# Reciprocal roots and mask casts on ScalarE, and new orders on all five engines

**Profile.** One profiled execution on the slowest core, in us unless ns is written; L12 is line 12 of the kernel. 1 busy time (PEld: TensorE's weight loads), 2 busy tenths in 40 slices (PEclk: granted clock), 3 DMA queues, 4 the chain that ended last, 5 costly groups with the idle time before them and its releaser, 6 DMA issues.

```text
span 149.7 us, 3458 instructions; the slowest of 8 cores (143.6 to 149.7 us)
## 1 busy us (share of the span) xinstructions
PE 115.0 (77%) x953; PEld 92.4 (62%) x953; DVE 104.6 (70%) x319; ACT 63.2 (42%) x147; POOL 83.7 (56%) x112
## 2 busy tenths in 40 slices
PE   0596555983998998899979999999987948986000
PEld 0355322662787885689858888889875937576000
DVE  4928978461989976394886585986794578467971
ACT  3072002327020776355753755728596243314010
POOL 7999822617900886308386234585588774436051
PEclk9999997799699999999999999999999995599755
DMA  3994000043230015000240000000000001000002
GB/s 92 225 316 177 8 0 2 4 109 114 70 128 4 13 31 180 8 7 0 67 152 0 4 4 0 11 2 0 4 4 0 0 7 37 0 0 15 25 0 72
DMA packets 5941, 7.09 MB, mean 47 GB/s; under 512 B 417, under 2 KB 4769, under 8 KB 5922
## 3 DMA queue, kind: packets, MB, share of 16 engines
q1 hardware_dynamic: 5778, 6.77, 15.3%
q10 hardware_dynamic: 144, 0.10, 0.4%
HBM read 3.07 MB, written 0.52 MB: 24 GB/s over the span
## 4 chain that ended last, share of the span: by engine, by line
PE 48%; DVE 18%; DMA 13%; issue 11%; POOL 2%; ACT 2%; SPq 1%; DVEq 1%; POOLq 1%; ACTq 0%
DMA qk_st<-hl 11%; PE bank L731 6%; PE bank L603 4%; PE bank L662 4%; PE bank L598 3%; DVE mx L1337 3%; PE bank L646 3%; DMA pack<-params 3%; PE bank L641 3%; PE bank L595 2%; PE bank L484 2%; PE bank L703 2%; DVE x_in L1448 2%; PE bank L729 2%; PE bank L565 2%
## 5 line engine op out<-in xcount | busy, mean ns | idle before, releaser
L1337 DVE TENSOR_REDUCE mx<-bank 128x2 f32<-128x512 f32 (+1 forms) x48 | 31.2, 680 | 8.4 <-PE bank L598 5.0
L1009 ACT ACTIVATE shared<-bank 128x512 f32<-128x512 f32 x48 | 27.5, 594 | 17.2 <-PE bank L641 9.1
L1771 POOL TENSOR_SCALAR_AFFINE_SELECT shared<-shared 128x1024 f32<-128x1024 f32 x16 | 17.5, 1092 | 16.4 <-ACT shared L1009 16.4
L1752 POOL TENSOR_SCALAR ve<-mv 128x2 f32<-128x2 f32 x16 | 3.5, 217 | 29.5 <-DVE mv L1260 29.4
L731 PE MATMUL bank<-w_hl,x_hl 128*128 128x256 f32 x96 | 17.0, 297 | 0.0
L603 PE MATMUL bank<-qk_st 126*128 126x256 f32 x64 | 14.9, 320 | 0.1
L731 PEld LDWEIGHTS bank<-w_hl,x_hl 128*128 128x128 f32 x96 | 14.9, 206 | 0.0
L641 PE MATMUL bank<-qk_st 128*128 128x256 f32 x64 | 14.5, 316 | 0.0
L1754 POOL TENSOR_TENSOR rs<-ve,half_neg 128x2 f32<-128x2 f32 x16 | 11.5, 717 | 2.4
L598 PE MATMUL bank<-qk_st 126*128 126x128 f32 x64 | 12.5, 320 | 0.0
L662 PE MATMUL bank<-shared,v_aug 128*32 128x256 f32 x128 | 10.5, 391 | 0.5 <-POOL shared L1771 0.5
(11 more groups left out here) (145 smaller groups left out, 262.9 us busy)
## 6 DMA issues: line engine op xcount, KB each, us to landing
qk_st<-hl SPq DMA_DIRECT2D x12, 256.0 KB
pack<-params SPq DMA_DIRECT2D x1, 780.0 KB, 12.1
pack<-params SPq DMA_DIRECT2D x1, 705.0 KB, 10.4
shared<-xt SPq DMA_DIRECT2D x2, 256.0 KB, 3.8
x_in<-x SPq DMA_DIRECT2D x2, 256.0 KB, 9.7
out<-u_lin SPq DMA_DIRECT2D x4, 128.0 KB, 1.8
pack<-params SPq DMA_DIRECT2D x1, 385.0 KB, 6.2
qk_st<-m_hl SPq DMA_DIRECT2D x16, 8.0 KB
```

What stands on the lines that cost most here:

```text
L1009: run(dst, src, ACT.Exp, scale=SCALE).then_inc(b_used.sem, 1)
L1337: vec.tensor_reduce(dst, query_bank(b, slot)[:, :].rearrange("p (g x) -> p g x", g=heads), AX.X, ALU.max).then_inc(a_used.sem, 1)
L1771: gp.affine_select(out=blocks, in_=blocks, compare_op=ALU.is_ge, fill=0.0, base=0, pattern=[[0, 2 * G], [1, P]], channel_multiplier=-1).th ...
```

**Old kernel.**

| | before |
|---|---|
| time, median of 3 (us) | 151.43 (151.36 to 151.49) |
| profiled execution: its own time (us) | 151.26 |
| profiled execution: span of the slowest core (us) | 149.7 |
| span of the eight cores (us) | 143.6 to 149.7 |
| PE / DVE / ACT / POOL busy (us) | 115.0 / 104.6 / 63.2 / 83.7 |
| chain that ended last, by engine | PE 48%, DVE 18%, DMA 13%, issue 11%, POOL 2%, ACT 2% |

**Reference program.**

```python
def layernorm(x): return (x - mean(x)) / sqrt(var(x) + 1e-5)
# block 0: causal linear attention, hidden size 64
q, k, v = phi(x @ W_q), phi(x @ W_k), x @ W_v           # phi = elu + 1
o = causal_sum(q, k, v) / max(sum(cumsum(k) * q), 1e-6)
x = layernorm(x + o @ W_o)                              # root0 below
# block 1: softmax attention with 16 heads of 8, then a mixture of 8 experts
q_in = rope(x)
ctx = causal_softmax_attention(q_in @ Wq.T + bq, q_in @ Wk.T + bk, x @ Wv.T + bv)
x1 = layernorm(x + ctx @ out_proj_w.T + out_proj_b) * ln1_w + ln1_b         # root1
gates = softmax(x1 @ gate_w.T + gate_b)                 # the two largest are kept
moe = sum(gate_e * (x1 @ expert_w[e].T + expert_b[e]) for e in top2)
y = layernorm(x1 + moe) * ln2_w + ln2_b                 # root2
x = layernorm(x + y)                                    # root3
```

**Patch.** The reciprocal root moves from GpSimd (add, pow) to ScalarE (Ln with eps as its bias, then Exp with a scale of -0.5); the two casts of the mask move from VectorE to ScalarE; the table that ScalarE loads first is asked for by Ln. GpSimd clears the third key stack later. The order of the calls is new on all five engines; of the orders, the start, some of the middle and the end are shown.

```diff
-        half_neg = sb("half_neg", [P, NT])
+        eps_tile = sb("eps_tile", [P, 1])
@@ SyncE
             features(0)
             features(1)
+            inputs(1)
             section(1)
             inputs(0)
             section(2)
-            inputs(1)
             section(3)
...
@@ TensorE
             lin_output(0)
+            first_warm(9)
+            lin_scores(1)
+            inputs(0)
+            value_bias_turned()
             lin_keys(1)
-            lin_scores(1)
-            first_warm(9)
-            value_bias_turned()
-            inputs(0)
             first_warm(2)
...
@@ ScalarE
-                run(table_tile[:, :], ones_r[:, 0:1].bitcast(F32), ACT.Exp)
+                run(table_tile[:, :], ones_r[:, 0:1].bitcast(F32), ACT.Ln)
+            def mask():
+                act.wait_ge(loaded[1].sem, loaded[1].at(0))
+                run(ident_b[:, :], ident, ACT.Copy)
+                act.wait_ge(loaded[2].sem, loaded[2].at(0))
+                run(above_b[:, :].rearrange("p (g x) -> p g x", g=G),
+                    cut["above"].unsqueeze(1).to_broadcast([P, G, P]), ACT.Copy).then_inc(above_set.sem, 1)
+            def inverse_root(mv, ve, rs, mv_ready, ve_ready, rs_ready, b):
+                act.wait_ge(mv_ready.sem, mv_ready.at(b))
+                run(ve[:, :].unsqueeze(2), mv[:, :, 1:2], ACT.Ln, bias=eps_tile[:, :]).then_inc(ve_ready.sem, 1)
+                act.wait_ge(ve_ready.sem, ve_ready.at(b))
+                run(rs[:, :], ve[:, :], ACT.Exp, scale=-0.5).then_inc(rs_ready.sem, 1)
...
             lin_o(0)
-            value_bias()
+            mask()
+            root0(0)
             inputs(0)
             keys_by_token(1)
+            root0(1)
             high_parts(0)
...
+            root2(2)
             gate_exps(3)
             norm2(2)
             norm3(1)
+            root2(3)
+            root3(2)
             norm3(2)
+            root3(3)
@@ VectorE
-                vec.memset(above_b[:, :], 0.0).then_inc(warm_set.sem, 1)
+                vec.memset(eps_tile[:, :], EPS)
-            def mask():
-                dve.wait_ge(loaded[1].sem, loaded[1].at(0))
-                vec.tensor_copy(ident_b[:, :], ident)
-                dve.wait_ge(loaded[2].sem, loaded[2].at(0))
-                dve.wait_ge(p2qk_ready.sem, p2qk_ready.at(0))
-                vec.tensor_copy(above_b[:, :].rearrange("p (g x) -> p g x", g=G),
-                                cut["above"].unsqueeze(1).to_broadcast([P, G, P])).then_inc(above_set.sem, 1)
...
             feature_map(1)
-            mask()
             denominators(0)
-            key_sums(1)
             lin_residual(0)
             statistics0(0)
             moments0(0)
-            lin_residual(1)
+            key_sums(1)
+            denominator_terms(1)
             norm0(0)
             rotary(0)
...
@@ GpSimd
-            def inverse_root(mv, ve, rs, mv_ready, ve_ready, rs_ready, b):
-                pool.wait_ge(mv_ready.sem, mv_ready.at(b))
-                gp.tensor_scalar(ve[:, :].unsqueeze(2), mv[:, :, 1:2], EPS, None, ALU.add).then_inc(ve_ready.sem, 1)
-                pool.wait_ge(ve_ready.sem, ve_ready.at(b))
-                gp.tensor_tensor(rs[:, :], ve[:, :], half_neg[:, :], ALU.pow).then_inc(rs_ready.sem, 1)
...
             key_constants(0)
             key_constants(1)
             query_constants(1)
             value_constants()
+            rotary(1)
+            rotary(2)
             key_constants(2)
-            root0(0)
-            root0(1)
-            rotary(1)
-            root0(2)
-            rotary(2)
             query_constants(2)
-            root0(3)
+            causal(0, 0)
             with_biases(0)
-            causal(0, 0)
...
```

More of the change, by code:

```diff
@@ L59 @@
 NPE = E // 2
-WARM = 0
 PACK = {}
@@ L258, in build @@
         eb_loaded = signal("eb_loaded", 1, 16)
-        warm_set = signal("warm_set")
         consts_set = signal("consts_set")
@@ L432, in _ @@
             section(2)
-            inputs(1)
             section(3)
             stack_rows(0)
-            expert_bias()
             stack_rows(1)
@@ L439, in _ @@
             maxima_rows(0, 1)
+            expert_bias()
             stack_rows(2)
@@ L457, in _ @@
             mm = nc.tensor.matmul
[L459 to L462, removed]
             def first_warm(n):
@@ L733, in experts @@
                 last.then_inc(ex_ready.sem, 1)
-            warm_up()
             lin_projections(0)
@@ L753, in _ @@
             inputs(1)
+            queries_keys(1)
             first_warm(5)
-            queries_keys(1)
             a_unit(0, 0, 0)
@@ L764, in _ @@
             a_unit(0, 2, 1)
+            maxima_turned(0, 0)
             a_unit(0, 2, 2)
-            maxima_turned(0, 0)
             a_unit(0, 3, 0)
@@ L778, in _ @@
             a_unit(1, 1, 1)
+            b_unit(0, 0, 2)
+            b_unit(0, 1, 0)
             a_unit(1, 1, 2)
-            b_unit(0, 0, 2)
             queries_keys(2)
-            b_unit(0, 1, 0)
-            a_unit(1, 2, 0)
             b_unit(0, 1, 1)
-            a_unit(1, 2, 1)
             b_unit(0, 1, 2)
             weighted(0, 0)
+            a_unit(1, 2, 0)
             b_unit(0, 2, 0)
+            b_unit(0, 2, 1)
+            a_unit(1, 2, 1)
+            values(2)
+            b_unit(0, 2, 2)
+            b_unit(0, 3, 0)
+            maxima_turned(1, 0)
             a_unit(1, 2, 2)
-            values(2)
+            weighted(0, 1)
             a_unit(1, 3, 0)
-            b_unit(0, 2, 1)
-            b_unit(0, 2, 2)
-            maxima_turned(1, 0)
+            b_unit(0, 3, 1)
             a_unit(1, 3, 1)
-            weighted(0, 1)
-            b_unit(0, 3, 0)
             a_unit(1, 3, 2)
-            b_unit(0, 3, 1)
+            b_unit(0, 3, 2)
+            weighted(0, 2)
+            maxima_turned(1, 1)
             a_unit(2, 0, 0)
-            b_unit(0, 3, 2)
             a_unit(2, 0, 1)
[L803 to L806, removed]
             b_unit(1, 0, 0)
@@ L809, in _ @@
             weighted(0, 3)
+            a_unit(2, 0, 2)
+            inputs(3)
             b_unit(1, 0, 2)
-            a_unit(2, 1, 1)
-            a_unit(2, 1, 2)
             b_unit(1, 1, 0)
             by_token(0, 0)
-            inputs(3)
             by_token(0, 1)
-            a_unit(2, 2, 0)
+            b_unit(1, 1, 1)
             queries_keys(3)
-            a_unit(2, 2, 1)
+            b_unit(1, 1, 2)
+            a_unit(2, 1, 0)
+            b_unit(1, 2, 0)
             context_turned(0)
-            b_unit(1, 1, 1)
@@ L822, in _ @@
-            a_unit(2, 2, 2)
-            b_unit(1, 1, 2)
             weighted(1, 0)
-            b_unit(1, 2, 0)
-            values(3)
             output(0)
             b_unit(1, 2, 1)
+            a_unit(2, 1, 1)
             b_unit(1, 2, 2)
+            values(3)
+            a_unit(2, 1, 2)
+            a_unit(2, 2, 0)
+            b_unit(1, 3, 0)
+            b_unit(1, 3, 1)
             maxima_turned(2, 0)
+            weighted(1, 1)
+            a_unit(2, 2, 1)
+            a_unit(2, 2, 2)
@@ L831, in _ @@
             a_unit(2, 3, 0)
+            x1_turned(0)
+            b_unit(1, 3, 2)
             a_unit(2, 3, 1)
-            b_unit(1, 3, 0)
             a_unit(2, 3, 2)
-            weighted(1, 1)
-            b_unit(1, 3, 1)
             a_unit(3, 0, 0)
+            weighted(1, 2)
+            b_unit(2, 0, 0)
+            maxima_turned(2, 1)
+            b_unit(2, 0, 1)
             a_unit(3, 0, 1)
-            b_unit(1, 3, 2)
-            weighted(1, 2)
-            maxima_turned(2, 1)
             a_unit(3, 0, 2)
-            b_unit(2, 0, 0)
@@ L844, in _ @@
-            x1_turned(0)
-            b_unit(2, 0, 1)
+            b_unit(2, 0, 2)
+            weighted(1, 3)
+            b_unit(2, 1, 0)
+            b_unit(2, 1, 1)
             a_unit(3, 1, 0)
-            weighted(1, 3)
-            b_unit(2, 0, 2)
-            b_unit(2, 1, 0)
             logits(0)
-            a_unit(3, 1, 1)
-            b_unit(2, 1, 1)
+            b_unit(2, 1, 2)
             by_token(1, 0)
             by_token(1, 1)
+            a_unit(3, 1, 1)
             a_unit(3, 1, 2)
-            b_unit(2, 1, 2)
+            weighted(2, 0)
@@ L857, in _ @@
             b_unit(2, 2, 0)
-            weighted(2, 0)
             b_unit(2, 2, 1)
             experts(0, 0)
+            maxima_turned(3, 0)
             b_unit(2, 2, 2)
-            a_unit(3, 2, 0)
-            context_turned(1)
             b_unit(2, 3, 0)
             weighted(2, 1)
-            output(1)
+            context_turned(1)
             b_unit(2, 3, 1)
-            maxima_turned(3, 0)
+            a_unit(3, 2, 0)
             a_unit(3, 2, 1)
             b_unit(2, 3, 2)
+            output(1)
@@ L871, in _ @@
             experts(0, 1)
             a_unit(3, 2, 2)
+            a_unit(3, 3, 0)
             weighted(2, 2)
-            a_unit(3, 3, 0)
+            b_unit(3, 0, 0)
+            b_unit(3, 0, 1)
+            a_unit(3, 3, 1)
```

(258 more changed lines are left out.)

**After the run.** Change in run time: -6.7%.

The changed kernel takes 141.31 us (median of 4 runs, 141.16 to 141.97) against 151.40 us: ratio 0.9335, 95% interval 0.9296 to 0.9374, so 10.1 us less. The forecast of 149.0 us had the sign, a quarter of the size, and a range that misses.

The account below looks back on a forecast made before the run. Bound by a load-to-first-stack chain up to 36 us, full TensorE from 78.5 to 109, small VectorE, GpSimd and ScalarE steps after 138. Gains 1.3 + 0.3 + 0.8 = 2.4 take 151.4 to 149.0 us, range 147.0 to 151.7.

Parts of the forecast that it names:

- The start: Input loads to first stack: VectorE freed of the casts, ScalarE waiting for section 2, first root about 20.4 us; gain 1.3 us.
- The middle: Stretch where TensorE is full: nothing gained there, but earlier stacks before 60 us may give 0.3 us.
- The end: After 138 us, small-step chain: two ScalarE steps replace VectorE's 1.48 us wait for the last root; last roots gain 0.8 us.
- The rival: ScalarE in order: roots awaiting moments hold back exponentials, 12 at 0.3 us cost 3.6, giving 152.6 us; chance of slower 0.16.
- The other branch: Ln and Exp on ScalarE not sharing one loaded table: worse still than 152.6 us; no size or separate chance given.

**Why the prediction was right in its sign and wrong in its size.**

**The main cause.** The 10.1 us come from three things, of which two pay only together. At the start a 3.5 us clear on GpSimd held VectorE's casts; with that clear alone moved later, the old kernel takes 147.4 us. With the roots and casts on ScalarE as well, still in the old orders, it takes 146.5 (145.9 to 147.4), not told apart from the clear alone, whose two executions took 146.5 and 148.2. With the late clear and the new orders, but pow on GpSimd, it takes 148.8 to 149.1, no less either. With roots and orders both it takes 141.3: under the new orders the roots are worth 7.5 us, and with the roots on ScalarE the orders are worth 5.2. By stretches, on the slowest core of each profile: 2.9 us up to the first transposes (1.3 was counted), 2.6 from there to the output of the last sequence (0.3), 3.2 from there to the end of the last product (nothing), 1.2 behind it (0.8), 9.9 in all.

**The start: a step that failed.** The prediction read VectorE's 3.68 us in the cast of above_b as mostly a wait for the load of section 2, so it gave ScalarE the same wait and saw the first root at 20.4 us. The trace said otherwise: the cast of ident_b just ahead needs no section 2, yet it ended at 18.06, as GpSimd's 3.52 us clear did at 17.99. With that clear alone moved, the two casts took 0.22 and 0.42 us. On three cores of the kernel before, the casts came ahead of the clear; there they took 0.2 to 1.0 us, and the spans are 143.6 to 146.1 us where the other five cores took 146.8 to 149.7. In the changed kernel ScalarE cast above_b at 15.16, although 256 KB more x lay ahead of the load, and the first root was there at 18.81. The first transposes came 2.9 us earlier where 1.3 was counted. The Trainium skill, "SBUF — State Buffer", section "Who interferes with whom", says that a cast of VectorE in its two-port mode and GpSimd share a port pair, held for a whole instruction by the one that issues first. The trace agrees from both sides: the held cast ends 0.07 us behind the clear's end, and on the three cores the clear begins 0.05 us behind the casts' end; in which mode the cast runs, the trace does not show. VectorE's scan and product beside GpSimd's clear of v_aug just before (11.44 to 14.17 us) took 0.68 and 0.42 us, no longer than elsewhere in the kernel.

**The middle: a step that failed.** "Full TensorE gives nothing", with 0.3 us for earlier stacks. TensorE was full from 78.5 to 109 us, but between 34 and 60 us it worked 22.25 of 26 us, and three waits for stacks by DMA, up to 78.6 us, cost 4.6 us. After, it worked 25.22, and one wait of 1.1 was left: the new list sets more work (a b_unit, a weighted product) ahead of the third sequence's first a_unit, and brings the last sequence's inputs to 59.2 us instead of 67.6. The first weighted product comes 5.3 us earlier, 2.9 of it from the start, and the first sequence's output 8.5 us. From the one to the other it takes 16.8 us instead of 20.0, with pow in the same orders too; with all operations moved but the old orders kept it takes 20.0, and the three waits (4.8 us) stay. Part of the lead is only work drawn forward: at the last sequence's output 5.5 us are left of the 8.5.

**The end: a step that failed in its reach.** Counted were 0.8 us for the last roots alone. But in VectorE's fixed list a late root delays every call behind it, long before the last ones: after 100 us VectorE waited 6.5 us in 8 waits for roots with pow under the new orders, and 1.8 in 2 with Ln and Exp. A root took 1.08 us from start to end with pow and 0.59 without, and the kernel with pow falls from 1.2 us behind at 100 us to 6.9 behind at the end. From the output of the last sequence to its turned x1, where nothing was counted, it took 7.4 us before and 4.1 after; pow in the new orders takes 5.2 there, ScalarE's roots in the old orders 5.8. From the last product to the end it was 12.5 us before and 11.3 after, so 1.2 for the counted 0.8, but near by luck: with ScalarE's roots in the old orders that stretch stays at 12.5, and with pow in the new orders it is 13.3.

**The rival.** ScalarE waiting in order for moments and holding back what follows was to cost 3.6 us. It waited 14.6 us at Ln after, but only 1.9 of it between 26 and 109 us, so no more than that was held back there. What did cost is the reverse, a root held back by the calls ahead of it: with the roots put one or two calls too late in ScalarE's old list, the kernel took 0.992 of the time before; three of them moved, 0.957. The other branch, two tables, did not occur: there is one load of 1.28 us.

**What was not the cause.** GpSimd's freed time: with 15.6 us of add and pow put back beside the new roots the time is 142.2 us. The casts' engine, once the clear is late: with pow and the new orders, 149.1 us with them on VectorE and 148.8 on ScalarE. TensorE's clock is a part, but not the main one. The slowest core before was granted 0.61 from 125 to 132 us, so mostly the lower level, 1.2 GHz, after 16 us in which TensorE was busy for 12.0; the 7.4 us just named fall there, and the cores at 1.00 took 4.8 to 5.2. Core 2 of that profile, granted 1.00 from 34 to 132 us and with its casts not held, still took 143.6 us, where the cores of the changed kernel took 137.2 to 139.8.

**Left open.** The intervals of the partial kernels are some 1.5 to 4% wide, so the shares are good to a microsecond or two. What the lower clock of single cores adds to each share is not separated. The roots in the partial kernels were placed by hand from a trace; a list laid anew around pow might do better than 148.8 us. The changed kernel with the early clear was not run, so it is not shown whether the casts on ScalarE alone would have escaped it.

**What to carry to other kernels.**

In fixed lists like these, what an operation costs can be its delay to the next engine in order and not its busy time: 15.6 us of pow and add off the path cost 0.9 us, on the path 7.5. Look at the waits for its result. A faster step and a new order have to be judged together, since either alone may show little. And where an instruction takes far longer than its like, look at what the neighbour engine was running when it ended, before blaming a load.

**What was not expected of the hardware.**

- A VectorE cast of 128x128 to bf16 took 3.55 us beside a 3.52 us clear on GpSimd and 0.22 us without it; the trace shows it as busy time, and no wait names it. Where the casts came first, the clear began 0.05 us behind their end.
- A 128x2 pow on GpSimd takes 0.71 us where its 128x2 add takes 0.22; Ln and Exp of the same size take 0.30 and 0.20 us on ScalarE, under one table load.
